# Fused cross-attention on one core: the transposes of a step moved into one group

## The diff under test

On TensorE a step's ten transposes (two of the probabilities, four of each x tile) now stand together, three matmuls into the 464-column passes of the second `project`. Before, they stood in three places: the first x tile ahead of the first `project`, the second ahead of the second `project`, the probabilities inside it. The second x tile is transposed into `psE`; the probabilities go into the first tile's bank of `psY` (`B_BANK[0]`), which is free between the first tile's `quad` on VectorE and the next step's first `project`. So `transpose_prob` also waits for that `quad`, and the first `project` also for `prob_lo`. On ScalarE and VectorE the splits follow the new order: probabilities, x tile 0, x tile 1. Two banks of prologue and drain move accordingly.

```diff
--- before.py
+++ after.py
@@ -198,7 +198,9 @@
         VAL_BANK = (psT[:], B_BANK[0], A_BANK[1])
         KSQ = (kSq0, A_BANK[1][:, 0:BS], B_BANK[1][:, 0:BS], psE[:, 0:BS])
         M_BANK = (B_BANK[0], A_BANK[0], psO[:], A_BANK[1])
-        C_BANK, D_BANK = psE[:], psD[:]
+        C_BANK, D_BANK = B_BANK[1], psD[:]
+        XT_BANK = (psT[:], psE[:])
+        PROB_T = B_BANK[0][0:S, 0:T * P]
 
 
         x_loaded = [[sem(f"x_loaded{b}{t}") for t in range(T)] for b in range(B)]
@@ -218,7 +220,7 @@
         z_ready, zg_ready, out_ready = sem("z_ready"), sem("zg_ready"), sem("out_ready")
 
         LAST = STEPS - 1
-        GAIN_P, SHIFT_P, MIX_P = A_BANK[0], B_BANK[0], A_BANK[1]
+        GAIN_P, SHIFT_P, MIX_P = A_BANK[0], psE[:], A_BANK[1]
         params_ready, gained_ready, out_tail = sem("params_ready"), sem("gained_ready"), sem("out_tail")
 
 
@@ -506,7 +508,7 @@
 
                 wait_if_positive(act, xT_psum, T, i, T * b + t + 1)
                 wait_if_positive(act, proj_psum, T, i, T * (b - 2) + t + 1)
-                nc.scalar.activation(x_hi[:, b % 2, t, :], psT[:], ACT.Copy).then_inc(x_hi_ready, 1)
+                nc.scalar.activation(x_hi[:, b % 2, t, :], XT_BANK[t], ACT.Copy).then_inc(x_hi_ready, 1)
 
             hi_part(0, 0, 0)
             act.wait_ge(cd_rows_psum, 1)
@@ -553,21 +555,19 @@
 
                 wait_if_positive(act, probT_psum, 1, i, b - 1)
                 wait_if_positive(act, mix_psum, T, i, T * (b - 4) + T)
-                nc.scalar.activation(prob_hi[:, b % 2, :], psE[0:S, 0:T * P], ACT.Copy).then_inc(prob_hi_ready, 1)
+                nc.scalar.activation(prob_hi[:, b % 2, :], PROB_T, ACT.Copy).then_inc(prob_hi_ready, 1)
 
             def body(b, i, live):
-                if live(0):
-                    hi_part(b, i, 0)
                 if live(3):
                     square(b, i, 0)
                 if live(4):
                     normalise(b, i, 0)
                 if live(2):
                     exponentials(b, i)
+                    prob_round(b, i)
                 if live(0):
+                    hi_part(b, i, 0)
                     hi_part(b, i, 1)
-                if live(2):
-                    prob_round(b, i)
                 if live(3):
                     square(b, i, 1)
                 if live(4):
@@ -651,7 +651,7 @@
             def lo_part(b, i, t):
 
                 wait_if_positive(dve, x_hi_ready, T, i, T * b + t + 1)
-                nc.vector.tensor_tensor(x_lo[:, b % 2, t, :], psT[:], f32(x_hi[:, b % 2, t, :]),
+                nc.vector.tensor_tensor(x_lo[:, b % 2, t, :], XT_BANK[t], f32(x_hi[:, b % 2, t, :]),
                                         ALU.subtract).then_inc(x_lo_ready, 1)
 
             dve.wait_ge(mean_psum, 1)
@@ -783,7 +783,7 @@
 
             def prob_rest(b, i):
                 wait_if_positive(dve, prob_hi_ready, 1, i, b - 1)
-                nc.vector.tensor_tensor(prob_lo[:, b % 2, :], psE[0:S, 0:T * P], f32(prob_hi[:, b % 2, :]),
+                nc.vector.tensor_tensor(prob_lo[:, b % 2, :], PROB_T, f32(prob_hi[:, b % 2, :]),
                                         ALU.subtract).then_inc(prob_lo_ready, 1)
 
             def body(b, i, live):
@@ -791,8 +791,6 @@
                     guard(b, i, live)
                 if live(3):
                     residual(b, i, 0)
-                if live(0):
-                    lo_part(b, i, 0)
                 if live(2):
                     shifted_logits(b, i)
                 if live(1):
@@ -800,11 +798,12 @@
                     scores_and_quad(b, i, 0)
                 if live(3):
                     residual(b, i, 1)
-                if live(0):
-                    lo_part(b, i, 1)
                 if live(2):
                     inverse_sum(b, i)
                     prob_rest(b, i)
+                if live(0):
+                    lo_part(b, i, 0)
+                    lo_part(b, i, 1)
                 if live(1):
                     part_of_scores(b, i, 1)
                     scores_and_quad(b, i, 1)
@@ -957,9 +956,9 @@
             def transpose_x(b, i, t):
 
                 pe.wait_ge(x_loaded[b][t], 16 * (i + 1))
-                wait_if_positive(pe, x_lo_ready, T, i, T * b + t)
+                wait_if_positive(pe, x_lo_ready, T, i, T * (b - 1) + t + 1)
                 for k in range(KD):
-                    last = nc.tensor.transpose(psT[:, k * P:(k + 1) * P], xs[:, b, t, k * P:(k + 1) * P], ident[:])
+                    last = nc.tensor.transpose(XT_BANK[t][:, k * P:(k + 1) * P], xs[:, b, t, k * P:(k + 1) * P], ident[:])
                 last.then_inc(xT_psum, 1)
 
 
@@ -998,11 +997,12 @@
 
             PASSES = [(a, w, k) for k in (1, 0, 2, 3) for a, w in parts3(x_hi, x_lo, proj_hi, proj_lo)]
 
-            def transpose_prob(b, i):
+            def transpose_prob(b, i, last_quad=None):
                 wait_if_positive(pe, prob_ready, T, i, T * (b - 2) + T)
                 wait_if_positive(pe, prob_lo_ready, 1, i, b - 2)
+                wait_if_positive(pe, quad_ready, T, i, T * (b - 1) + 1 if last_quad is None else last_quad)
                 for t in range(T):
-                    last = nc.tensor.transpose(psE[0:S, t * P:(t + 1) * P], prob[:, b % 2, t, :], ident[:])
+                    last = nc.tensor.transpose(PROB_T[:, t * P:(t + 1) * P], prob[:, b % 2, t, :], ident[:])
                 last.then_inc(probT_psum, 1)
 
             def project(b, i, t, between=None):
@@ -1012,6 +1012,8 @@
                     pe.wait_ge(t_copied, 2 * 16 * KD)
                 wait_if_positive(pe, x_lo_ready, T, i, T * (b - 1) + t + 1)
                 wait_if_positive(pe, quad_ready, T, i, T * (b - 2) + t + 1)
+                if t == 0:
+                    wait_if_positive(pe, prob_lo_ready, 1, i, b - 2)
                 first = isinstance(i, int) and (i, b, t) == (0, 1, 0)
                 if first:
                     pe.wait_ge(m_lo, 1)
@@ -1042,17 +1044,20 @@
                                             start=(n == 0), stop=(n == 2))
                 last.then_inc(mix_psum, 1)
 
-            def body(b, i, live):
+            def transposes(b, i, live):
+                if live(2):
+                    transpose_prob(b, i)
                 if live(0):
                     transpose_x(b, i, 0)
+                    transpose_x(b, i, 1)
+
+            def body(b, i, live):
                 if live(1):
                     project(b, i, 0)
                 if live(3):
                     mix(b, i, 1, 3)
-                if live(0):
-                    transpose_x(b, i, 1)
                 if live(1):
-                    project(b, i, 1, transpose_prob if live(2) else None)
+                    project(b, i, 1, lambda b, i: transposes(b, i, live))
                 if live(2):
                     mix(b, i, 0, 2)
 
@@ -1063,7 +1068,7 @@
             mix(1, END, 1, 3)
             pe.wait_ge(quad_ready, T * STEPS)
             keep_busy(8, B_BANK[1])
-            transpose_prob(1, END)
+            transpose_prob(1, END, T * STEPS - T * B * END)
             mix(1, END, 0, 2)
             mix(2, END, 1, 3, MIX_P)
 
```

## The program it belongs to

```python
text_p = einsum('bld,dh->blh', H_l, W_text) + b_text      # H_l: x, 4 x 2048 x 512
audio_p = einsum('bsd,dh->bsh', H_a, W_audio) + b_audio   # H_a: context, 4 x 77 x 384
Q = layer_norm(text_p, g1, beta1); K = layer_norm(audio_p, g2, beta2); V = audio_p
alpha = softmax(einsum('blh,bsh->bls', Q, K) / sqrt(512))
H_hyper = einsum('bls,bsh->blh', alpha, V)
H_hyper = einsum('blh,hk->blk', H_hyper, W_out) + b_out
return layer_norm(H_hyper + H_l, g_out, beta_out)
```

## Baseline

| what | value |
|---|---|
| time before, median of 3 runs | 295.65 us (294.21 to 296.03) |
| profiled execution, its own time / its span | 295.2 us / 293.5 us |
| busy share: TensorE, VectorE, ScalarE, GpSimd | 94%, 80%, 64%, 72% |
| TensorE busy from 75 to 270 us, all windows | 100%, granted clock 1.00 |
| one step in that stretch (start of the second x tile's transposes, 175.04 to 182.10 us) | 7.06 us |
| VectorE busy, 120 to 150 us | 26.05 of 30 us |
| GpSimd busy, 120 to 150 us | 26.85 of 30 us |
| chain of waits, by engine | PE 87%, DMA 4%, SPq 3%, DVE 2% |

### One profiled run, no edit

One profiled execution on the slowest core, in us unless ns is written; L12 is line 12 of the kernel. 1 busy time (PEld: TensorE's weight loads), 2 busy tenths in 40 slices (PEclk: granted clock), 3 DMA queues, 4 the chain that ended last, 5 costly groups with the idle time before them and its releaser, 6 DMA issues.

```text
span 293.5 us, 6243 instructions
## 1 busy us (share of the span) xinstructions
PE 275.1 (94%) x1729; PEld 248.0 (84%) x1729; DVE 234.5 (80%) x664; ACT 188.1 (64%) x467; POOL 210.0 (72%) x229
## 2 busy tenths in 40 slices
PE   6599999999999999999999999999999999999850
PEld 5578858989999999999999999999999999999730
DVE  2079774688888898888888988888888888888774
ACT  3257254335777777767777777777777777776661
POOL 5028700011588898889888988898889888888984
PEclk9599999999999999999999999999999999999995
DMA  6904993232244434444444444344434444442124
GB/s 178 299 18 121 319 365 130 61 112 74 71 136 151 146 144 143 146 142 154 155 154 144 143 143 143 143 143 143 148 142 160 156 149 155 160 159 93 74 107 179
DMA packets 20643, 43.31 MB, mean 148 GB/s; under 512 B 2019, under 2 KB 4655, under 8 KB 20631
## 3 DMA queue, kind: packets, MB, share of 16 engines
q1 hardware_dynamic: 20007, 42.11, 42.2%
q10 hardware_dynamic: 624, 1.06, 1.4%
HBM read 21.19 MB, written 16.78 MB: 129 GB/s over the span
## 4 chain that ended last, share of the span: by engine, by line
PE 87%; DMA 4%; SPq 3%; DVE 2%; issue 1%; ACT 1%; POOL 1%; POOLq 0%; DVEq 0%
PE psY L1029 40%; PE psO L1041 15%; PE psT L962 9%; PE psY L1019 7%; DMA zs<-in_ctx_dram 3%; SPq L294 3%; PE psE L1005 2%; PE psY L938 2%; PE psY L982 2%; PE psY L878 1%; PE psT L909 1%; PE psT L938 1%; DMA val_lo<-zs 1%; DVE hid L765 1%; PE psE L867 1%
## 5 line engine op out<-in xcount | busy, mean ns | idle before, releaser
L1029 PE MATMUL psY<-proj_hi,x_hi 128*128 128x464 f32 (+3 forms) x256 | 85.8, 335 | 0.0
L1029 PE MATMUL psY<-proj_hi,x_lo 128*128 128x464 f32 (+3 forms) x256 | 82.9, 324 | 0.0
L1029 PE MATMUL psY<-proj_lo,x_hi 128*128 128x464 f32 (+3 forms) x256 | 82.9, 324 | 0.0
L382 POOL TENSOR_TENSOR zs<-zs,shift 128x512 f32<-128x512 f32 x59 | 76.1, 1290 | 4.6
L376 POOL TENSOR_TENSOR zs<-zs,gain 128x512 f32<-128x512 f32 x59 | 76.3, 1293 | 1.0 <-ACT zs L539 1.0
L388 POOL TENSOR_TENSOR rstd<-stat_eps,neg_half 128x4 f32<-128x4 f32 x31 | 31.6, 1018 | 51.4 <-DVE stat_eps L754 51.4
L509 ACT ACTIVATE x_hi<-psT 128x512 fp32r<-128x512 f32 x64 | 38.4, 600 | 39.6 <-PE psT L962 39.6
L528 ACT ACTIVATE waste_act<-hid,sc 128x512 bf16<-128x512 f32 x64 | 45.9, 717 | 7.6 <-DVE hid L765 5.6
L1029 PEld LDWEIGHTS psY<-proj_hi,x_lo 128*128 128x128 f32 x256 | 48.3, 189 | 1.5
L1029 PEld LDWEIGHTS psY<-proj_hi,x_hi 128*128 128x128 f32 x256 | 48.5, 189 | 0.7
L1029 PEld LDWEIGHTS psY<-proj_lo,x_hi 128*128 128x128 f32 x256 | 48.5, 189 | 0.7
(11 more groups left out here) (212 smaller groups left out, 472.3 us busy)
## 6 DMA issues: line engine op xcount, KB each, us to landing
xs<-in_x_dram SPq DMA_DIRECT2D x64, 256.0 KB, 3.0
out_dram<-zs SPq DMA_DIRECT2D x29, 512.0 KB, 3.8
out_dram<-zs SPq DMA_DIRECT2D x6, 256.0 KB, 2.0
xs<-in_L_xattn_W_text_dram SPq DMA_DIRECT2D x4, 256.0 KB, 6.7
xs<-in_L_xattn_W_out_dram SPq DMA_DIRECT2D x1, 1024.0 KB, 12.6
wa<-in_L_xattn_W_audio_dram SPq DMA_DIRECT2D x1, 768.0 KB, 10.1
proj_hi<-proj_hi SPq DMA_DIRECT2D x1, 768.0 KB, 5.7
proj_lo<-proj_lo SPq DMA_DIRECT2D x1, 768.0 KB, 6.9
```

The lines of the kernel that those rows point to most:

```text
L382: nc.gpsimd.tensor_tensor(zs[:, q, t, :], zs[:, q, t, :], shift[:], ALU.add).then_inc(out_ready, 1)
L1029: last = nc.tensor.matmul(psY[:, t, to:to + n0], part[:, par, t, k * P:(k + 1) * P], w[:, q, at:at + n0], start=(n == 0), stop=(n == len(P ...
```

## A guess before measuring

The prediction took TensorE's gapless matmul list, 7.06 us per step, as the bound: 295.65 - 4.2 (fewer switches) + 1.0 (near tie with the loop through the other engines) = 292.4 us, range 289.8 to 297.5.

## On the chip

Slower: a run takes 5.0% more time than it did.

| | before | after |
|---|---|---|
| median, ten runs each | 295.27 us | 308.99 us |
| ratio | | 1.0499, 95% interval 1.0449 to 1.0550: slower |
| profiled execution, own time / span | 295.2 / 293.5 us | 306.32 / 304.6 us |
| mean step between about 90 and 240 us | 7.058 us (21 steps, 91.75 to 239.97) | 7.511 us (20 steps, 90.37 to 240.59) |
| TensorE busy, 120 to 150 us | 30.00 of 30 us | 29.09 of 30 us |

A forecast was written before the change was run, and what follows sets the result against it.

The forecast's parts named there:

- Leaving a group of transposes costs 0.07 us, so grouping saves 0.14 us per step: On TensorE: three transpose groups per step become one, removing two switches of 0.07 us each, 0.14 us per step.
- The 4.2 us on the gain side: Whole kernel: the 0.14 us saved per step on TensorE, over some 30 steps, taken off 295.65 us.
- The loop comes to about 6.9 us and nearly ties with TensorE: VectorE and GpSimd, from transposes through guard, root, logits and first quad: about 6.9 us, against TensorE's new list of 6.92.
- the loss from the near tie: Whole kernel: loop and TensorE's list nearly equal, costing 0.03 us per step, about 1 us in all.
- The strongest way to the other side: 7.2 us per step, 300 us: Loop with omitted semaphore delays takes 7.2 us, TensorE waits every step, 300 us; slower by over 1% had chance 0.15.
- The exponentials end at about the same time: On ScalarE: the exponentials end at about the same 6.9 us at which the first tile's quad allows the next transposes.
- Prologue and drain keep their lengths: Before and after the repeating steps: prologue and drain were to keep their order and lengths.

## Looking back

### Why the prediction was wrong

**The outcome.** A gain of 1% was forecast and a loss of 5% came, 308.99 against 295.27 us. The main cause is the order of the operations on VectorE that came with the grouping. Both x_lo now stand between prob_lo and the second tile's sc and quad, so the guard starts 4.09 us after the probability transposes instead of 2.66. From the guard a root on GpSimd, the logits and the first tile's quad follow, beside them the exponentials on ScalarE, and only then may the next transposes start, which made a loop of 7.51 us per step around a TensorE that needs 7.1. With the order of before and the new banks and waits kept, the kernel took 294.38 us (ratio 1.0043, 0.9996 to 1.0091). With nothing but the second x_lo moved into the wait for the root, it took 298.92 us.

**"Leaving a group of transposes costs 0.07 us, so grouping saves 0.14 us per step": the first step that failed.** The slow first matmul behind a group was read as the price of a switch. It reads rather as the end of the last transposes. In a step without waits (quad cut to 64 columns) ten grouped transposes cost 1.10 us, and before, in three places, 1.09: 0.11 each. The 4.2 us on the gain side were never there; the step without waits even took 7.09 to 7.10 us against 7.06. A count of the whole group would have warned of it: four transposes take 0.36 us to the next start, and with the 0.07 behind them that is 0.43 or 4 x 0.108, while two take 0.23.

**"The loop comes to about 6.9 us and nearly ties with TensorE": the step that decided the outcome.** The mechanism was named rightly, down to nearly all operations; its length was too small by 0.6 us. So the loss from the near tie was put at 0.03 us per step, where 0.45 was measured. Piece by piece: the guard was expected 3.75 us behind the transposes and came at 4.09; guard to the end of the root was 1.26 as summed; for the stretch behind the root, up to the next transposes, the sum left 1.9 us and 2.18 passed, of which 2.03 up to the end of the first quad (195.32) and 0.15 until the transposes started. One operation stands in neither list of the prediction, the sc_part ahead of each tile's sc: in both places sc starts 0.33 us after it. How much of that the estimates held is not on record. Summing an in-order list by lengths comes out too short here where one operation waits for the one just before it.

On this wait the Trainium skill, "VectorE: DVE Perf Modes", section "The DRAIN you can't avoid", tells of a chain of eight copies that took the same time with a semaphore after each as with one at the end, so that the semaphore cost nothing extra there. This trace differs: operations without such a wait start 0.07 to 0.09 us before the recorded end of the one ahead (x_lo 0.69 us long, the next at +0.60), while sc starts 0.10 us after the end of sc_part. Here the measurement decides: some 0.18 us for each such wait, and this one is on the loop twice.

**"The strongest way to the other side: 7.2 us per step, 300 us".** The direction and the mechanism were right, and the chance of 0.15 for any loss over 1% was too small: of two lengths that nearly tie, the one that leaves out its handovers is the longer. The step was 7.51 and not 7.2 us.

**"The exponentials end at about the same time".** Nearly: they ended 0.09 us behind the first quad in the step from 187.94 to 195.47 us (195.41 against 195.32), about as in every fourth step, and up to 0.19 us ahead of it in the others. The quad set the start: the transposes followed it by 0.15 or 0.16 us in every step. The near tie matters, because shortening one branch alone gives little: with the root cut from 1.02 to 0.55 us the step fell by only 0.16 us, and then TensorE waited for the exponentials alone.

**"Prologue and drain keep their lengths"** held: the repeating steps account for 13.6 of the 13.7 us, and behind the last transposes 12.86 us passed before and 12.81 after.

The busy share hid the loss. TensorE's fell from 30.00 to 29.09 us in 30, 3%, while the step grew by 6.4%. The Trainium skill, "Perfetto Trace Analysis", section "Identifying the Most-Contended Engine", warns that the matmul busy share is not a good measure of how close a kernel is to its roofline. The trace agrees that it measures poorly: the distance from 187.41 to 187.94 us is 0.32 us over the usual 0.21, and only 0.15 us of it are listed as idle, since the matmul's record of 0.37 us covers the rest.

The exponentials' branch alone would hold the changed kernel at about 7.35 us per step: that is the step with the root cut to one column, in which the transposes followed the exponentials by 0.04 to 0.06 us every time. Two kernels meant to take this branch away, with the exponentials moved to the head of ScalarE's list, in one of them with the second x_lo moved too, built a longer loop through GpSimd instead (389.0 and 386.93 us).

What stays open: TensorE's own list is 0.03 to 0.04 us longer in the grouped order, and the transposes explain only 0.01 of it.

### What to carry to other kernels

Before moving work in a software pipeline with in-order engines, write down the loop that leads from one operation to the same one a step later, through every engine, by start-to-start distances from the trace and with a handover at every semaphore, one to the own engine included. If it comes within a few per cent of the bounding engine's list, reckon with its being longer; here 6.9 us became 7.51. When a producer on the bounding engine is moved, ask what its consumers now stand in front of, and put those with slack into a wait that is there anyway: one x_lo moved behind the residual gave back about 10 of 13.7 us. Where two engines release the same operation, compare the distances from the end of each to its start over many steps: the constant one is the one that holds it. And price a supposed switching cost by a whole group, not by the first instruction behind it.

### What the runs showed of the hardware

- A float32 transpose of 128 x 128 costs TensorE about 0.11 us at a granted clock of 1.00, in groups of two, four or ten. The first matmul behind a group takes 0.07 to 0.09 us longer to the next start than usual.
- On VectorE, sc waits for the sc_part just before it, which takes 0.23 us, and starts 0.33 us after its start. The quad, which doesn't wait for the sc before it (0.24 us), starts 0.16 us after that one's start.
- TensorE's transposes start 0.15 to 0.16 us behind the recorded end of VectorE's quad where they wait for it, and 0.04 to 0.06 us behind that of ScalarE's exponentials where they wait for these.
- GpSimd's root costs by its columns: 1.02 us for four, 0.55 for one.
- Moving the first tile's square and normalisation behind the exponentials and splits on ScalarE took the step from 7.51 to 10.23 us: the root on GpSimd stands behind the work that waits for this normalisation.
